# The carried state in 32 columns and four small products, and inverse deviations begun by GpSimd's power operation

**Profiler page.** How to read it: one execution, slowest core, us unless ns; L and a number is a source line. 1 busy time by engine, 2 the same in 40 slices (tenths; PEclk the granted TensorE clock), 3 DMA queues, 4 the chain that set the end, 5 groups by cost and what they waited for, 6 DMA issues and landing times. The chain is left out here.

```text
span 1352.8 us, 27100 instructions
## 1 busy us (share of the span) xinstructions
PE 1110.7 (82%) x9330; PEld 793.0 (59%) x9330; DVE 928.3 (69%) x1990; ACT 683.4 (51%) x1662; POOL 486.7 (36%) x450
## 2 busy tenths in 40 slices
PE   2893205999999988789998896979998899989997
PEld 2563103777767655556665564656666566667774
DVE  5446264777777666667777774887778887876664
ACT  1462002555555545556566662656666555555553
POOL 2020702330332344331221114655665533445451
PEclk8796555999999989999999997989998999999998
DMA  9940202332333332222221214222322223332220
GB/s 318 378 174 8 102 16 78 102 112 83 108 104 103 91 98 90 84 79 62 66 62 55 61 33 144 80 84 62 87 73 60 69 72 86 90 92 86 81 68 16
DMA packets 83583, 125.72 MB, mean 93 GB/s; under 512 B 9088, under 2 KB 65920, under 8 KB 79360
## 3 DMA queue, kind: packets, MB, share of 16 engines
q1 hardware_dynamic: 73216, 98.86, 24.0%
q0 software_dynamic: 10240, 25.18, 5.8%
HBM read 71.32 MB, written 52.69 MB: 92 GB/s over the span
## 5 line engine op out<-in xcount | busy, mean ns | idle before, releaser
L1314 DVE SCALAR_TENSOR_TENSOR att<-reach,endrel,wide 128x1024 f32<-128x1024 f32 x160 | 204.8, 1280 | 104.9 <-PE wide L1237 92.2
L1423 POOL TENSOR_TENSOR kvw<-kvw,hq 128x512 f32<-128x512 f32 x128 | 170.7, 1336 | 222.8 <-ACT kvw L1520 216.9
L735 POOL DMA_INDIRECT gst<-attended_rows,idxs x128 | 137.5, 1074 | 256.9 <-DVE att L1314 131.9
L204 POOL DMA_INDIRECT routed_rows<-hq,idxs x128 | 128.1, 1001 | 277.5 <-DVE att L1314 164.1
L1551 DVE TENSOR_TENSOR epp<-kvw,epp 128x512 fp32r<-128x512 f32 x160 | 161.0, 1006 | 93.7 <-ACT epp L1525 91.8
L1468 PE MATMUL bank<-epp,w2p 128*128 128x512 f32 x480 | 176.2, 476 | 4.7 <-DVE epp L1551 4.6
L1458 PE MATMUL bank<-hp,w1p 128*128 128x512 f32 x480 | 144.7, 411 | 4.6 <-POOL hp L1374 4.6
L1212 PE MATMUL bank<-kvw,turned 128*128 x320 | 143.5, 531 | 5.7 <-issue 2.6
L1520 ACT ACTIVATE kvw<-bank 128x512 f32<-128x512 f32 x160 | 94.4, 590 | 104.7 <-PE wide L1458 101.9
L1458 PE MATMUL wide<-hp,w3p 128*128 128x512 f32 x480 | 142.0, 405 | 0.0
L1525 ACT ACTIVATE epp<-kvw 128x512 fp32r<-128x512 f32 x160 | 100.3, 627 | 76.3 <-DVE kvw L1558 71.9
(11 more groups left out here) (252 smaller groups left out, 1945.7 us busy)
## 6 DMA issues: line engine op xcount, KB each, us to landing
hq<-weight_rows SPq DMA_DIRECT2D x16, 2048.0 KB, 9.7
routed_rows<-zero SPq DMA_DIRECT2D x4, 5120.0 KB, 24.5
rows<-routed_rows SPq DMA_DIRECT2D x80, 256.0 KB
attended_rows<-ob SPq DMA_DIRECT2D x80, 128.0 KB
out<-fin SPq DMA_DIRECT2D x16, 256.0 KB, 2.4
routed_rows<-hq,idxs POOLq DMA_INDIRECT x128
gst<-attended_rows,idxs POOLq DMA_INDIRECT x128
hq<-in_ew SPq DMA_DIRECT2D x3, 512.0 KB, 6.1
```

The source lines that it names most:

```text
L204: pool.indirect_dma_start(hs[s], bass.IndirectOffsetOnAxis(idxs[:, t, k:k + 1], 0), hq[:, t, :], None, bounds_check=BLOCKS[s] * P - 1, oob ...
L735: pool.indirect_dma_start(gst[:, u, k, :], None, orow[s], bass.IndirectOffsetOnAxis(idxs[:, t, k % TOPA:k % TOPA + 1], 0), bounds_check=BL ...
L1314: dve.scalar_tensor_tensor(out=att[:, n % 2, :, :], in0=reach[:, :, :].rearrange("p a c -> p (a c)").unsqueeze(1) .to_broadcast([P, 4, 2 * ...
L1423: pool.tensor_tensor(g, g, rows_of(b % 2, n, n + 1), ALU.mult).then_inc(s_eu, 1)
```

**Timings so far.**

| what | us |
|---|---|
| median of 3 runs | 1360.31 |
| the profiled execution's time | 1354.58 |
| its span | 1352.8 |
| PE, DVE, ACT, POOL busy | 1110.7, 928.3, 683.4, 486.7 |
| 300 to 400 us (blocks): PE, DVE, POOL busy | 98.36, 72.43, 23.97 |
| 500 to 600 us (blocks): PE, DVE, POOL busy | 83.18, 66.84, 39.99 |
| 1000 to 1150 us (units): PE, DVE, POOL busy | 136.33, 121.74, 71.61 |

**Computes.**

```python
def step(Sst, qkv):                      # chunk_linear_attn
    qb, kb, vb = qkv
    attn = jnp.einsum('bihd,bjhd->bhij', qb, kb) * causal
    intra = jnp.einsum('bhij,bjhe->bihe', attn, vb)
    inter = jnp.einsum('bihd,bhde->bihe', qb, Sst)
    Sst = Sst + jnp.einsum('bjhd,bjhe->bhde', kb, vb)
    return (Sst, intra + inter)
...
out = (restored * rw[..., None, None]).sum(axis=2)
out = out * jax.lax.rsqrt(jnp.mean(out * out, axis=-1, keepdims=True) + EPS) * norm_w
...
x = x + ga * _L0_attn_ref(h, ...)
h = _layernorm(x, axis=-1) * (1 + cb) + sb
x = x + gb * _L0_ffn_ref(h, ...)
```

**Modification.** Of the state of a block only two heads' 32 columns are kept per partition: the state product becomes four products of 32 output partitions and 32 columns, the mask and the sum run over 32 columns a block, and the carried product becomes four 32x32 products. The off-diagonal part within each 32x32 is masked by `pairm`. The carried states leave the tile `hq`, and so VectorE no longer waits for the first scatters before it clears them. GpSimd raises the variances to the power -0.5 and VectorE adds one Newton round (3 operations in one slot, 10 in three before).

```diff
-        PERIOD, GATHER, CHAIN, ROUTE = 10, 19, 10, 33
+        PERIOD, GATHER, CHAIN, ROUTE = 10, 19, 3, 33
...
+        def post_roots(pool, slot):
+            b = at(-5, slot, NB + 1)
+            if b is not None:
+                pool.wait_ge(s_cc, 2 * min(b + 1, NB))
+                pool.wait_ge(s_nv, b)
+                if b:
+                    pool.wait_ge(s_on, b)
+                    pool.wait_ge(s_fx, b - 1)
+                pool.tensor_tensor(inv[:, roots_of(b)], var[:, roots_of(b)], half[:, roots_of(b)],
+                                   ALU.pow).then_inc(s_np, 1)
...
                     if n == 1:
-                        link(n, dve.tensor_scalar(y.bitcast(I32), v.bitcast(I32), -0.5, float(0x5f3759df), ALU.mult,
-                                                  ALU.add))
-                    elif n % 3 == 2:
+                        dve.wait_ge(s_np, b + 1)
                         link(n, dve.tensor_tensor(t, y, y, ALU.mult))
-                    elif n % 3 == 0:
+                    elif n == 2:
...
-            for step, ops in ((-5, (1, 4)), (-4, (4, 8)), (-3, (8, CHAIN + 1))):
+            for step, ops in ((-3, (1, CHAIN + 1)),):
...
-        sh = tb("sh", [P, 2, P])
-        kf, km, qm, sm = (hq[:, 4 * i:4 * i + 4, 0:D] for i in range(4))
+        sh = tb("sh", [P, 2, 2 * DK])
+        sm = tb("sm", [P, 4, 2 * DK])
+        pairm = tb("pairm", [P, 2 * DK])
+        kf, km, qm = (hq[:, 4 * i:4 * i + 4, 0:D] for i in range(3))
...
                     post_pool(pool, n)
+                    post_roots(pool, n)
...
-                        mm = pe.matmul(bank[3][:, m % 2 * P:(m % 2 + 1) * P], km[:, m % 4, :], vx[:, m % 6, :, 0:DK],
-                                       start=True, stop=True)
+                        for p in range(4):
+                            r = slice(32 * p, 32 * p + 32)
+                            mm = pe.matmul(bank[3][r, m % 2 * 2 * DK:(m % 2 + 1) * 2 * DK], km[:, m % 4, r],
+                                           vx[:, m % 6, 2 * p:2 * p + 2, 0:DK], start=True, stop=True)
...
-                    pe.matmul(bank[2][:, n % 2 * P:(n % 2 + 1) * P], sm[:, (n + 3) % 4, :], qm[:, n % 4, :],
-                              start=(n % 2 == 0), stop=True, skip_group_check=True)
+                    for p in range(4):
+                        r = slice(32 * p, 32 * p + 32)
+                        pe.matmul(bank[2][r, n % 2 * P:(n % 2 + 1) * P], sm[r, (n + 3) % 4, :], qm[r, n % 4, :],
+                                  start=(n % 2 == 0), stop=True, skip_group_check=True)
...
-                    dve.tensor_tensor(sh[:, :, :], bank[3][:, 0:2 * P].rearrange("p (a c) -> p a c", c=P),
-                                      headm[:, :].unsqueeze(1).to_broadcast([P, 2, P]), ALU.mult).then_inc(s_sh, 1)
+                    dve.tensor_tensor(sh[:, :, :], bank[3][:, 0:4 * DK].rearrange("p (a c) -> p a c", c=2 * DK),
+                                      pairm[:, :].unsqueeze(1).to_broadcast([P, 2, 2 * DK]),
+                                      ALU.mult).then_inc(s_sh, 1)
...
-                dve.wait_ge(s_scat[0], 16 * NT * TOPA * SUPER[0])
+                dve.tensor_reduce(pairm[:, :], headm[:, :].rearrange("p (g c) -> p c g", c=2 * DK), AX.X, ALU.max)
```

More of the change, by code:

```diff
@@ L656, in adaln_block @@
         tmp = kept("tmp", [P, NV])
+        half = kept("half", [P, NV])
         offset = kept("offset", [P, NT])
@@ L686, in adaln_block @@
         s_nv = sem("norm_variance")
+        s_hm = sem("exponents_made")
+        s_np = sem("root_inverted")
         s_nc = sem("deviation_chain")
@@ L737, in post_pool, with roots_of @@
                                             bounds_check=BLOCKS[s] * P - 1, oob_is_err=False).then_inc(s_g[u], 16)
+        def roots_of(b):
+            return slice(0 if b < NB else NT * H, NV if b else NT * H)
+        def post_roots(pool, slot):
[8 more added lines that the diff above has]
+                                   ALU.pow).then_inc(s_np, 1)
         def post_act(act, slot):
@@ L880, in invert @@
             def invert(b, lo, hi):
-                r = slice(0 if b < NB else NT * H, NV if b else NT * H)
-                y, v, t = inv[:, r], var[:, r], tmp[:, r]
+                y, v, t = (w[:, roots_of(b)] for w in (inv, var, tmp))
                 def link(n, ins):
@@ L1025, in adaln_block @@
         att = tb("att", [P, 2, 4, 2 * P])
-        sh = tb("sh", [P, 2, P])
-        kf, km, qm, sm = (hq[:, 4 * i:4 * i + 4, 0:D] for i in range(4))
-        assert NT * B0[1] >= 16
+        sh = tb("sh", [P, 2, 2 * DK])
+        sm = tb("sm", [P, 4, 2 * DK])
+        pairm = tb("pairm", [P, 2 * DK])
+        kf, km, qm = (hq[:, 4 * i:4 * i + 4, 0:D] for i in range(3))
+        assert NT * B0[1] >= 12
         oTs = tb("oTs", [P, 2 * P])
@@ L1067, in _ @@
                 sent = [NT * TOPA * B0[1]]
+                pool.memset(half[:, :], -0.5).then_inc(s_hm, 1)
+                pool.wait_ge(s_hm, 1)
                 def scatters(n):
@@ L1424, in _ @@
                     post_pool(pool, NBK + k)
+                    post_roots(pool, NBK + k)
                     if n == 3 and 0 < b < NB - 1:
```

**Predicted.** The prediction took TensorE's time per attention block, and its few waits for VectorE, to set the pace. From 1360 us it took about 11 us for TensorE and 4 us for waits: 1345 us, between 1328 and 1360, chance 0.74 faster.

**Effect.** The kernel now needs 5.0% more time.

The change makes the kernel slower: 1422.87 us against 1355.23 us (medians of 10 runs each), ratio 1.0495 with a 95% interval of 1.0463 to 1.0527. The profiled execution took 1416.97 us; its span is 1415.2 us, 62.4 us over the span before.

A forecast was written before the change was run, and what follows sets the result against it.

The forecast's parts named there:

- priced the power at about 0.9 us: GpSimd, one power operation per batch: 36 columns at ten times a product's cost per column, about 0.9 us.
- GpSimd is mostly idle: GpSimd, power operation added per batch: the engine was taken to be mostly idle; the sum has no term for it.
- The way to the other side: Narrow products cost 0.05 us a block more, power stalls expert weighting: 1360 + 8 + 5 = 1373 us; slower, chance 0.16.
- Its other term: TensorE in the attention blocks: four narrow products cost 0.05 us a block more, from more instructions; 8 us in all.
- TensorE's saving: State and carried products in the attention blocks: 0.05 to 0.15 us saved a block together, 8 to 24 us over 160.
- 4 us with the shorter inversion: Seven VectorE operations fewer per batch cut the carried product's 7.4 us wait for masked states: 4 us with similar waits.
- about what was forecast: TensorE, four small products in place of one: at most 0.32 us, from eight attend products in 0.64 us.

**Why the prediction was wrong.**

The prediction said 1345 us, faster, between 1328 and 1360; the kernel took 1422.87 us, 67.6 us more than before.

- **The main cause is the length of GpSimd's power operation.** With the power alone, and the state kept as before, the kernel lost 58 us (1414.19 against 1356.23 us). With a plain product of the same 36 columns in the power's place, same waits and same hand-over, the whole change fell back to 1371.76 us, what the state change alone takes (1370.52). The prediction had priced the power at about 0.9 us, ten times a product's cost per column (1336 ns for 512 columns), and put nothing for it in its sum. It takes 6.16 us for 36 columns, 0.17 us a column, some 65 times the product's 2.6 ns. This is the step that failed: the multiple was a guess that no row bore out.
- **"GpSimd is mostly idle" was true of the span (busy for 36% of it) and not of the stage.** In the expert units GpSimd weights each unit in order, in the chain from ScalarE's gate to VectorE's product. A 6.16 us operation in front of a weighting makes VectorE wait: 60.9 us in the first 70 units against 23.3 before. There one power costs 4.9 us more than a product in its place, and a second power 6.5 us; in the attention blocks, where GpSimd only issues gathers and scatters, the first costs 2.2 us and a second one about 0.5 us.
- **The way to the other side was the right mechanism with the wrong size.** It let the power stall the weighting by 0.5 us in ten batches; the cost is 4.9 us in each of the seven batches of the first 70 units. Its other term, 0.05 us a block for the four narrow products, was near the 0.07 us that the traces show (next point).
- **TensorE's saving was there in the state product and was lost in the carried product.** The prediction took 0.05 to 0.15 us a block off for both together, from eight attend products in 0.64 us. With the carried product in four, alone, the kernel was 23.4 us slower; with the state product in four, alone, 5.3 us slower. In the traces the carried product takes 0.13 us a block more (medians 0.55 against 0.42 us from the start of the last 128-column record in front to the scores' first load), and the state step of the change 0.11 us a pair of blocks less (0.91 against 1.02 us from attend's first load to the load behind the state step), which leaves about 0.07 us a block more: an estimate of 11 us over 160 blocks, where the state change alone lost 14.3.
- **What the prediction left out there is when the weights can load.** In the first 70 blocks (kernel before, kernel after and carried product in four) a load behind products of the same tile shape begins within 0.02 us of the start of the last record in front (medians), so under it; where the tile shape changes it begins 0.20 to 0.26 us after that start, near the record's end. The 32x32 carried products put one more such change into every block, between a 128x128 shape in front and the scores' 32x128 behind; the 128x32 state products have the shape of attend's in front, so that change only moves behind them. Behind a 512-column product one sees it at a glance: in the kernel before, the 128x128 carried weights began to load at 649.66 us under the product of 649.23 to 650.25; in the run with the state change alone the 32x32 ones began at 662.61, at the end of such a product (661.65 to 662.67), and the scores' weights behind them had 16.7 us of unexplained idle time (450 to 800 us) instead of 0.8. That these late loads are the whole 23.4 us was not isolated. The Trainium skill (TensorE: Matmul & The Clock Gate, The mechanism) says that a weight load is pulled ahead of running products when it targets a row group that does not conflict or the background buffer; the trace shows the pulling ahead for the 128x128 weights, and not for these 32x32 ones.
- **Fewer columns bought little in the state product.** A quarter of the columns saved those 0.11 us a pair, with 16 product records for 4. The Trainium skill (TensorEngine Tiling (Array Packing), Instruction Overhead) warns not to take the tiling factor from a dimension that is already small, and gives every product a fixed overhead; the small saving is in keeping with it.
- **The two splits alone add up to 28.7 us, the whole state change costs 14.3 us.** Where the difference of about 14 us lies was not shown. The narrower mask (421 to 219 ns) and sum can hold part of it: the carried product's wait for the mask fell from 7.4 to 3.7 us (in the first 70 blocks from 2.9 us in 11 places to none), and the prediction counted 4 us with the shorter inversion. But they were not tried alone, and the state product tried alone wrote to other columns than in the change, with a step of 1.05 us a pair against 0.91.
- **The parts do not add exactly.** 58 and 14.3 us are 72.3, the whole change costs 67.6. Both delay the same blocks 70 to 150 (21.6 and 16.2 us alone, 29.6 together); in the first 70 units, where the state change does nothing alone (0.2 us), the power costs 27.9 us alone and 33.9 with it, which was not explained.
- **The clock has a part that was not isolated.** TensorE's granted clock, as a share of 2.4 GHz, fell from 0.98 to 0.94 in blocks 70 to 150 and from 0.93 to 0.89 in the first 70 units; with the power twice it was 0.84 there. The rows in the last section show one fall behind a stall: TensorE idle for 7.13 us to 607.36, the clock at the lower level (0.50, 1.2 GHz) from 603.6 to 613.8, and the scores' products at 1.24 us where they take 0.73.

**What to carry to other kernels.**

An operation that no row prices needs a bound for its length before it goes into an engine's order, and the question is not how idle that engine is over the span but what stands behind the operation in the stage where it runs. A product split into array tiles is judged by the time from the product in front to the load behind, and not by its own busy time: here the four small carried products took about what was forecast (0.35 us from their first load to the next, against 0.32) and still cost 0.13 us a block, while their weights no longer loaded under the product in front. A split that brings in a tile shape of its own is to be looked at for that first.

**What was not expected of the hardware.**

- GpSimd's power, over 128 partitions, took 5.47 us for 32 columns and 6.16 us for 36, so 0.17 us a column. The one of 4 columns took 1.46 us, and a second one right behind it 1.00 us; a plain product in the same place took 0.66 us, where 36 columns elsewhere took 0.26, so that some 0.4 us of the 1.46 seem to belong to the place.
- Between 450 and 850 us, ScalarE and VectorE sometimes stand idle for 2 to 9 us, for a releaser that the profile calls remote, while GpSimd issues three or more indirect DMAs back to back: before the change VectorE's score mask had 12.0 us of this in 4 places, after it 37.6 us in 12, mostly behind a power. ScalarE shows it before and after. What holds them was not found. Timeline of the kernel after, the longest of these stretches, in which eight indirect DMAs follow the power (six of them left out):

```profile
590.48 6.16 POOL L754 TENSOR_TENSOR inv<-var,half 128x36 f32<-128x36 f32 x1 [3.88 <-issue]
596.84 1.05 POOL L204 DMA_INDIRECT routed_rows<-hq,idxs  x1 [0.20 <-issue]
...
606.17 0.98 POOL L204 DMA_INDIRECT routed_rows<-hq,idxs  x1 [0.31 <-issue]
...
606.92 0.38 ACT L1179 ACTIVATE oTs<-bank 128x256 f32<-128x256 f32 x1 [9.12 <-remote]
```

and TensorE there:

```profile
597.96 0.73 PE L1257 MATMUL wide<-turned,kx 32*128 32x128 f32 x16
...
607.36 0.69 PE L1246 MATMUL bank<-ident,oTs 128*128 128x128 f32 x2 [7.13 <-issue]
...
608.98 1.24 PE L1257 MATMUL wide<-turned,kx 32*128 32x128 f32 x16
```

Busy times of PE, PEld, DVE, ACT and POOL, granted clock, DMA share and GB/s from 603.6 to 613.8 us:

```profile
603.60:613.80 10.20, 6.44 (x66) 4.34 (x66) 3.08 (x11) 2.57 (x9) 2.93 (x3) 0.50 0.18 59
```
